# Cross-attention and eight dense experts on one core: Silu in the first pass, bursts of exponentials, f16 values in front

## The diff under test

In the first pass ScalarE computes Silu where it computed Tanh, and VectorE does one multiply for a hidden tile, not two; the passes behind it keep Tanh. The four exponentials of a sequence are then issued back to back in the first pass. In front, sequences 0 and 1 now use the column-tiled products of 16-bit parts that the other sequences use: the values are split in three parts by GpSimd for all sequences at once, and the probabilities in two. The normalised rows of chunk 1 move from GpSimd to ScalarE. Some transposes whose results are not used (warm) are put between TensorE's work in front. Scores and exponentials alternate between two PSUM banks each, the first sequence of a chunk starts three steps later in the pass, and the rows and queries of the next chunk are prepared about ten steps later.

```diff
-        OFF = (0, 9)
+        S_BANK = (SC_BANK, 7)
+        P_BANK = (SH_BANK, SC_BANK)
+        OFF = (3, 9)
...
+            for j in range(2):
+                pool.wait_ge(s_vsb, j + 1)
+                for a in range(2):
+                    n, c0 = 2 * j + a, 16 * a + DH * j
...
+                    pool.tensor_copy(value_block(v_part[0], j, a, c0), value_block(v_sb, j, a, 0)).then_inc(s_v1, 1)
+                    pool.wait_ge(s_v1, n + 1)
+                    pool.tensor_tensor(value_block(v_res, j, a, 0), value_block(v_sb, j, a, 0), value_block(v_part[0], j, a, c0), ALU.subtract).then_inc(s_vr, 1)
+                    pool.wait_ge(s_vr, n + 1)
+                    pool.tensor_copy(value_block(v_part[1], j, a, c0), value_block(v_res, j, a, 0)).then_inc(s_v2, 1)
+                    pool.wait_ge(s_v2, n + 1)
+                    pool.tensor_tensor(value_block(v_part[2], j, a, c0), value_block(v_res, j, a, 0), value_block(v_part[1], j, a, c0),
+                                       ALU.subtract).then_inc(s_v3, 1)
+            pool.wait_ge(s_v3, 4)
+            for r in range(R):
+                prob_low(0, r)
...
             for r in range(R):
                 exps(0, r, SH0_BANK[0][r])
+                high_part(0, r)
...
+                nc.scalar.activation(xn[:, t, :], x_sb[:, 4 + t, :], ACT.Identity, scale=rstd[:, 4 + t:5 + t], bias=shift1[:, t:t + 1]).then_inc(s_xn, 1)
...
+                if i < UN:
+                    nc.scalar.activation(sg[i % 2][:, :], ps[:, u % 2, :], ACT.Silu, scale=fac[:, g, 7:8]).then_inc(s_sg, 1)
+                else:
+                    nc.scalar.activation(sg[i % 2][:, :], ps[:, u % 2, :], ACT.Tanh, scale=fac[:, g, 0:1]).then_inc(s_sg, 1)
...
+                if c == 0 and 10 <= s < 12:
+                    high_part(b, 2 * (s - 10))
+                    high_part(b, 2 * (s - 10) + 1)
...
+            def all_exps(b):
+                for r in range(R):
+                    exps(b, r, P_BANK[r % 2])
...
+                    for b, s in pieces(c, k):
+                        if c == 0 and s == 9:
+                            all_exps(b)
...
+                if i < UN:
+                    dve.wait_ge(s_u, i + 1)
+                    nc.vector.scalar_tensor_tensor(out=h32[:, i % 4, :], in0=ps[:, 2 + u % 2, :], scalar=fac[:, i // FT // EA, 1:2],
+                                                   in1=sg[i % 2][:, :], op0=ALU.mult, op1=ALU.mult).then_inc(s_h, 1)
...
-            for r in range(R):
-                first_values(0, r)
...
+            warm(4, O_BANK[0])
             maxima_T(1, MT0_BANK)
+            pe.wait_ge(s_v3, 4)
+            warm(8, O_BANK[0])
+            values(0)
...
-                        if k == 14:
-                            pe.wait_ge(s_p, n_exp(CB * c + CB, R - 1))
+                        if k == 23:
+                            pe.wait_ge(s_p, n_exp(CB * c + CB + 1, R - 1))
                             rows_T(c + 2)
```

More of the change, by code:

```diff
@@ L86, in build @@
         k_rows = sb("k_rows", [P, R, B, LK], F32R)
-        v_first = sb("v_first", [P, CB, PAIRS, VC])
-        v_part = [sb(f"v_part{n}", [P, B - CB, PAIRS, 32], BF16) for n in range(3)]
+        v_part = [sb(f"v_part{n}", [P, B, PAIRS, 32], BF16) for n in range(3)]
         v_ones = sb("v_ones", [P, 2, 32], BF16)
@@ L323, in _, with value_block @@
             pool.wait_ge(s_vone, 5)
+            def value_block(tile, j, a, c0):
+                return tile[LK * j:LK * j + LK, :, :, :].rearrange("p b (g a) c -> p (b g) a c", a=2)[:, :, a, c0:c0 + DH]
+            for j in range(2):
+                pool.wait_ge(s_vsb, j + 1)
+                for a in range(2):
+                    n, c0 = 2 * j + a, 16 * a + DH * j
+                    if n > 0:
+                        pool.wait_ge(s_v3, n)
+                    pool.tensor_copy(value_block(v_part[0], j, a, c0), value_block(v_sb, j, a, 0)).then_inc(s_v1, 1)
[9 more added lines that the diff above has]
+                prob_low(0, r)
             add_bo(0)
             root(4, 8, 3)
-            for t in range(4):
-                norm_rows(1, t)
+            for r in range(R):
+                prob_low(1, r)
             root2(0)
+            root2(1)
             pool.wait_ge(s_kl, R)
             pool.wait_ge(s_mask, 2)
-            for h in range(2):
-                key_operand(2, h)
+            for b in range(CB, 2 * CB):
+                for h in range(2):
+                    key_operand(b, h)
             add_bo(1)
-            root2(1)
-            for h in range(2):
-                key_operand(3, h)
             def attention(b, s):
@@ L465, in _ @@
             first_rows_T(0)
+            first_rows_T(1)
             for j in range(2):
-                first_values(j)
-            first_rows_T(1)
+                values_copy(j)
             act.wait_ge(s_bq, 64)
@@ L482, in _ @@
                 exps(0, r, SH0_BANK[0][r])
+                high_part(0, r)
             for r in range(R):
                 shift_rows(1, r, MT0_BANK)
[L485 to L489, removed]
+            for r in range(R):
+                exps(1, r, SH0_BANK[1][r])
+                high_part(1, r)
             for r in range(R):
                 key_high(r)
-            out_T(1)
+            for t in range(4):
+                second_rows(t)
             rows_high(0)
[L494 to L498, removed]
             rows_T(1)
             query_high(1)
+            act.wait_ge(s_table, 1)
+            nc.scalar.activation(silu_c[:, :], half_c[:, :], ACT.Silu).then_inc(s_table, 1)
             act.wait_ge(s_fac, 1)
@@ L504, in _, with gate @@
             rows_high(1)
-            def gate_tanh(i, u):
+            def gate(i, u):
+                g = i % UN // FT // EA
                 act.wait_ge(s_g, i + 1)
                 if i >= 2:
-                    act.wait_ge(s_m, i - 1)
-                nc.scalar.activation(sg[i % 2][:, :], ps[:, u % 2, :], ACT.Tanh, scale=fac[:, i % UN // FT // EA, 0:1]).then_inc(s_sg, 1)
+                    if i - 2 < UN:
+                        act.wait_ge(s_h, i - 1)
+                    else:
+                        act.wait_ge(s_m, i - 1 - UN)
+                if i < UN:
+                    nc.scalar.activation(sg[i % 2][:, :], ps[:, u % 2, :], ACT.Silu, scale=fac[:, g, 7:8]).then_inc(s_sg, 1)
+                else:
+                    nc.scalar.activation(sg[i % 2][:, :], ps[:, u % 2, :], ACT.Tanh, scale=fac[:, g, 0:1]).then_inc(s_sg, 1)
             def high(i):
@@ L522, in first_experts_out, with attention @@
                 nc.scalar.activation(yA[:, :], ps[:, Y_BANK, :], ACT.Copy, scale=fac[:, 0, 2:3]).then_inc(s_ya, 1)
-            def attention(b, s):
+            def attention(b, s, c):
                 if s == 4:
@@ L527, in attention @@
                 if 7 <= s < 9:
[L528 to L531, removed]
+                    shift_rows(b, 2 * (s - 7), S_BANK[b % 2])
+                    shift_rows(b, 2 * (s - 7) + 1, S_BANK[b % 2])
+                if c > 0 and 9 <= s < 13:
+                    exps(b, s - 9, P_BANK[(s - 9) % 2])
                     high_part(b, s - 9)
+                if c == 0 and 10 <= s < 12:
+                    high_part(b, 2 * (s - 10))
+                    high_part(b, 2 * (s - 10) + 1)
                 if s == 22:
                     rows_high(b)
+            def all_exps(b):
+                for r in range(R):
+                    exps(b, r, P_BANK[r % 2])
             for c in range(NC):
@@ L538, in _ @@
                     i, e, u = c * UN + k, k // FT, k % FT
-                    gate_tanh(i, u)
+                    gate(i, u)
                     for b, s in pieces(c, k):
-                        attention(b, s)
+                        attention(b, s, c)
                     if c + 2 < NC:
-                        if k == 14:
+                        if k == 23:
                             rows_T(c + 2)
-                        if k == 16:
+                        if k == 25:
                             query_high(c + 2)
@@ L562, in _ @@
             nc.vector.memset(ctxT[DC:DC + 1, :, :, :], 1.0).then_inc(s_ones, 1)
[L563 to L566, removed]
             dve.wait_ge(s_ident, 1)
@@ L732, in _ @@
                 weights_max(e)
-            first_norm_out(0)
+            second_shift()
+            norm_out(0)
             weights_max(2)
@@ L840, in _ @@
                         weight_low(u - 1, e + 1)
-                    if c == 0 and k in (4, 5, 6, 7):
-                        dve.wait_ge(s_v2, 4)
-                        value_last(k % 4 // 2, k % 2)
-                    if c == 0 and k in (1, 3, 5, 7):
-                        weights_max(EA + k // 2)
+                    if c == 0 and k in (1, 2, 4, 5):
+                        weights_max(EA + (1, 2, 4, 5).index(k))
+                    if c == 0 and k == 6:
+                        weights_top(1)
                     if c == 0 and k == 8:
-                        weights_top(1)
```

(112 more changed lines are left out.)

218 lines of the change are left out of this document (79 added, 139 removed).

## The program it belongs to

```
# x (8, 256, 128), ctx (8, 64, 64), 16 heads of 8, 8 experts (all of them on every row)
q = layernorm(x) @ Wq + bq;  k = ctx @ Wk + bk;  v = ctx @ Wv + bv     # split in 16 heads
attn = softmax(q k^T / sqrt(8));  x = x + (attn v) @ Wo + bo
h = layernorm(x)
for e in range(8):
    acc += (silu(h @ Wg[e]) * (h @ Wu[e])) @ Wd[e]                      # 128 -> 512 -> 128
return x + acc
```

## Where the time went without the edit

| | before |
|---|---|
| median of 3 runs | 391.27 us (391.03 to 392.57) |
| profiled execution | 393.49 us, span 391.7 us |
| TensorE busy | 344.9 us (88%) |
| VectorE busy | 302.2 us (77%) |
| ScalarE busy | 235.9 us (60%) |
| GpSimd busy | 222.1 us (57%) |
| first gate matmul | 61.13 us |
| VectorE's sum of a pass, first and last start | 173.2 and 386.9 us |

### One profiled run, no edit

How to read it: one execution, slowest core, us unless ns; L and a number is a source line. 1 busy time by engine, 2 the same in 40 slices (tenths; PEclk the granted TensorE clock), 3 DMA queues, 4 the chain that set the end, 5 groups by cost and what they waited for, 6 DMA issues and landing times.

```text
span 391.7 us, 5669 instructions
## 1 busy us (share of the span) xinstructions
PE 344.9 (88%) x1911; PEld 182.7 (47%) x1911; DVE 302.2 (77%) x513; ACT 235.9 (60%) x428; POOL 222.1 (57%) x216
## 2 busy tenths in 40 slices
PE   8599952687888889799979998999999989999994
PEld 6489630342444434344535453445554544444441
DVE  7973474699999999789748878777789877777773
ACT  4624232565966976446957945469788455666661
POOL 6140240246794694546993976447749455565552
PEclk9955555788999999999999999999999999999999
DMA  3990001100000110000000100000000000000000
GB/s 85 341 347 20 1 0 34 47 1 1 0 3 5 38 41 2 0 2 28 1 2 23 42 18 0 1 29 0 2 1 3 0 2 8 20 2 0 3 0 27
DMA packets 13713, 11.51 MB, mean 29 GB/s; under 512 B 2674, under 2 KB 11636, under 8 KB 13684
## 3 DMA queue, kind: packets, MB, share of 16 engines
q1 hardware_dynamic: 13684, 11.15, 9.5%
HBM read 7.74 MB, written 1.05 MB: 22 GB/s over the span
## 4 chain that ended last, share of the span: by engine, by line
PE 35%; POOL 10%; issue 4%; DVE 2%; ACT 2%; POOLq 0%; DVEq 0%; ACTq 0%
PE ps L1048 11%; PE ps L1050 10%; PE ps L1049 10%; POOL hl L350 6%; POOL p_lo L305 2%; PE ps L944 1%; ACT sg L510 1%; DVE gated L787 1%; ACT hh L516 1%; POOL xn L288 1%; DVE yT L821 1%; PE ps L900 0%; ACT q_op L433 0%; PE ps L949 0%; DVE h L793 0%
## 5 line engine op out<-in xcount | busy, mean ns | idle before, releaser
L350 POOL TENSOR_TENSOR hl<-h,hh 128x512 f16<-128x512 f32 x128 | 149.4, 1168 | 129.2 <-ACT hh L516 128.6
L510 ACT ACTIVATE sg<-ps,fac 128x512 f32<-128x512 f32 x128 | 87.7, 685 | 88.1 <-PE ps L1050 87.3
L787 DVE SCALAR_TENSOR_TENSOR gated<-sg,ps 128x512 f32<-128x512 f32 x128 | 87.5, 683 | 43.3 <-ACT sg L510 42.9
L1048 PE MATMUL ps<-xh,w 128*128 128x512 f16 x256 | 99.1, 387 | 16.7 <-DVE q_lo L610 5.3
L1049 PE MATMUL ps<-xl,w 128*128 128x512 f16 x256 | 98.9, 386 | 0.0
L1050 PE MATMUL ps<-xh,w 128*128 128x512 f16 x256 | 98.7, 386 | 0.0
L793 DVE SCALAR_TENSOR_TENSOR h<-ps,gated 128x512 f32<-128x512 f32 x128 | 88.6, 692 | 11.7
L516 ACT CAST hh<-h 128x512 f16<-128x512 f32 x128 | 78.3, 612 | 14.7 <-DVE h L793 14.3
L1048 PE MATMUL ps<-hh,w 128*128 128x512 f16 x128 | 49.3, 385 | 3.7 <-ACT yA L522 1.4
L1048 PEld LDWEIGHTS ps<-xh,w 128*128 128x128 f16 x256 | 25.3, 99 | 53.3 <-issue 9.5
L1050 PE MATMUL ps<-hh,w 128*128 128x512 f16 x128 | 49.0, 383 | 0.0
(11 more groups left out here) (129 smaller groups left out, 387.1 us busy)
## 6 DMA issues: line engine op xcount, KB each, us to landing
w<-in_L_ffn_Wg SPq DMA_DIRECT2D x4, 512.0 KB, 8.4
w<-in_L_ffn_Wu SPq DMA_DIRECT2D x4, 512.0 KB, 8.6
w<-in_L_ffn_Wd SPq DMA_DIRECT2D x4, 512.0 KB, 8.9
q_op<-q_hi SPq DMA_DIRECT2D x48, 32.0 KB, 1.9
out_rows<-y_sb SPq DMA_DIRECT2D x4, 256.0 KB, 2.1
x_sb<-in_x SPq DMA_DIRECT2D x3, 256.0 KB, 7.2
q_op<-q_lo SPq DMA_DIRECT2D x24, 32.0 KB, 1.9
x_sb<-in_x SPq DMA_DIRECT2D x2, 128.0 KB, 2.3
```

Source lines behind the costliest of these rows:

```text
L350: pool.tensor_tensor(hl[i % 4][:, :], h32[:, i % 4, :], hh[i % 4][:, :], ALU.subtract).then_inc(s_hl, 1)
L510: nc.scalar.activation(sg[i % 2][:, :], ps[:, u % 2, :], ACT.Tanh, scale=fac[:, i % UN // FT // EA, 0:1]).then_inc(s_sg, 1)
L787: nc.vector.scalar_tensor_tensor(out=gated[i % 2][:, :], in0=sg[i % 2][:, :], scalar=1.0, in1=ps[:, u % 2, :], op0=ALU.add, op1=ALU.mult). ...
L1048: nc.tensor.matmul(dst, w16[:, m, e, cols], hi, start=start, stop=False)
```

## A guess before measuring

VectorE was taken to set the first pass's pace, and TensorE to bound the last two passes. Savings of 19 us (first pass), 5 (front) and 3 (second pass) made 27 off 391: 364 us, range 349 to 377.

## On the chip

The edit cost 0.96% of the run time.

| | before | after |
|---|---|---|
| median | 391.15 us (10 runs) | 394.66 us (10 runs) |
| ratio to before | | 1.0096 (95%: 1.0058 to 1.0133) |
| profiled execution | 393.49 us, span 391.7 | 393.27 us, span 391.5 |
| VectorE busy | 302.2 us | 284.8 us |
| ScalarE busy | 235.9 us | 246.8 us |

The change makes the kernel slower by about 1%, where 27 us less were forecast. One of the ten runs of the kernel before took 863.71 us and is not in the ratio.

The account below looks back on a forecast made before the run.

Parts of the forecast that it names:

- The step from busy time to the length of the first pass: First pass over the experts: with VectorE, ScalarE and TensorE at 72 to 86 us, 108 us becomes some 89, 19 less.
- 21.9 us of multiplies: First pass, VectorE: Silu removes one of two operations per hidden tile, 32 times 0.683 us, leaving about 72 us busy.
- That part was foreseen: Start of the first pass: most of TensorE's 6.2 us wait for the query operand goes, counted within the 19 us.
- The prediction's sum, 94 of 108 us on VectorE: First pass: VectorE, busy 94 of 108 us against TensorE 86, ScalarE 70 and GpSimd 63, sets the pace.
- 5 times 1.28 is 6.4 us: First pass, ScalarE: two bursts need four function-table loads, plus one for Tanh, bringing ScalarE to about 76 us.
- such stalls: First pass: ScalarE's bursts stall TensorE and VectorE as long as the multiply saved; with a 6 us front delay, about 397 us.
- The gain of perhaps 3 us in the second pass: Second pass: two PSUM banks for exponentials and scores give perhaps 3 us.
- The front's gain of 5 us: Before the first pass: column-tiled value products replace f32 ones of about 7 us per sequence; 5 us saved despite GpSimd's added work.
- little of it from the dummies: Front: the unused transposes contribute little of the 5 us saved there.

## Looking back

### Why the prediction was wrong

The forecast was 364 us, 27 below 391; measured were 394.66, ratio 1.0096 (1.0058 to 1.0133). The main cause: the time that the change freed on VectorE in the first pass was for the most part not what its tiles waited for, and the bursts of exponentials took back most of what was freed, so that the first pass beyond its first step went from 93.6 to 93.2 us only. And the second pass, where a gain of 3 was forecast, lost 8.2 us, 6.1 of them because GpSimd's operations now stand beside a short VectorE operation and keep it out.

**The step from busy time to the length of the first pass failed.** The prediction took 21.9 us of multiplies off VectorE, saw VectorE, ScalarE and TensorE at 72 to 86 us of work, and put the pass at 89 us where it was 108. The work came out about as reckoned: VectorE's busy time fell by 23.2 us, to 73.6, and ScalarE's rose to 73.9. But VectorE's idle time in the pass rose from 15.3 to 29.7 us, and the pass fell by 8.8 us only (112.1 to 103.3). Of that, 7.0 us are one step: from tile 0 to tile 1 it went from 9.6 to 2.6 us, since the attention no longer asks for the query operands before they are loaded. That part was foreseen and right.

What the multiplies were worth is shown by two edits of the changed kernel. With Tanh and two multiplies, and the exponentials spread over the tiles, the first pass took 98.6 us and the kernel 399.35; with Silu, spread in the same way and without table loads, 89.5 and 388.48. So the freed multiply is worth 9.1 us of the pass (10.9 by the medians), less than half of the 22. Most of the rest stays in the seventeen tiles 6 to 22: about 11.6 us of multiplies went there (an estimate from 0.683 each), and the gain is 1.4 us (50.7 to 49.3). ScalarE is busy for 90% or more in ten of them, and four, 13 to 16, take 11.1 us with Tanh and with Silu alike, ScalarE being busy for 10.7. The prediction's sum, 94 of 108 us on VectorE, was an average that showed VectorE as the busiest engine and not how close behind it ScalarE stands in single tiles.

**"5 times 1.28 is 6.4 us" of table loads, added to ScalarE's busy time, failed as a price.** The number of loads and their length were right, but they were added as if they could be done at any time. A load, four exponentials and a load are one block (1.28, 2.27 and 1.28 us); no gate starts for 6.1 us in the first burst, and VectorE, with nothing to multiply, waits 4.1 us. With the exponentials of the first pass computed as Silu and spread over the tiles, the kernel was 6.2 us faster (388.48 against 394.66) and its first pass 6.3, so that of Silu's 9.1 us in the pass only 2.8 were left. The prediction had named such stalls as what could make the kernel slower. The Trainium skill says, in ScalarE: Activation LUTs, section What ACT_TABLE_LOAD costs, that a switch of sets costs about 1283 ns for the load and 1380 ns for draining. By that the four loads of the two bursts would be an estimated 10.6 us. The trace agrees with the load (1.28 us) and not with the rest: between the cast that ends at 93.24 us and the exponential that starts at 94.55 us lie 1.31 us, load included.

**The gain of perhaps 3 us in the second pass failed: it lost 8.2.** The prediction looked at the two PSUM banks and not at what the shifted steps put beside each other. With the first sequence three tiles later and the bias addition at tile 23, VectorE's normalisation of the first sequence (tile 23) meets two key operands, the bias addition and the low parts on GpSimd. Its two operations, 0.59 us in front, took 5.75 us, TensorE stood 4.35 us, and after that stand its granted clock was the lower of its two levels (1.2 of 2.4 GHz): 0.72 and 0.85 over two stretches of 8 us, where the stretch before had 1.00. With the key operands and the addition moved out of the way, and nothing else, the normalisation took 2.54 us, the clock stayed at 1.00, the pass fell from 87.6 to 81.5 us and the kernel to 390.36 us. That is the clearest of the runs: 6.1 us in the pass, 4.3 by the medians. The Trainium skill says, in SBUF — State Buffer, section SBUF: two separate sides, that some VectorE operations (those in a two-port mode, or with two SBUF inputs beside a GpSimd operation that reads SBUF) share a pair of SBUF ports with GpSimd, that whoever starts first holds it for the whole instruction, and that the other "fully blocks". The trace agrees in that the normalisation, from SBUF to SBUF, ends right after a GpSimd operation; that it runs in such a mode, no run shows. The traces show more: VectorE can be kept out for a whole train. In the changed kernel and its six edits the first of the two operations ended here 0.08 or 0.09 us after the last GpSimd operation of the train, be it of two, three, five or six. It is not so everywhere. In the first pass of the same kernel VectorE got in after each of the same operations (2.17 us for its two), and in the kernel before too, beside an unbroken run (2.24 us). What makes the difference stays open.

**The front's gain of 5 us, "little of it from the dummies", was near in size in the trace (3.9 us) and wrong in its reason.** Without the unused transposes the kernel took 398.6 us, 3.9 more, and the first tile started at 65.4 us, later than the 62.6 of the kernel before. So by these traces the rest of the change in front costs time, 2.8 us, and the transposes pay for it; which of its parts costs it was not told apart. Nor is the gain steady: in five profiles with the same front the first tile started between 58.7 and 63.8 us.

The sum of the traces is then: front -3.9, query operands -7.0, rest of the first pass -0.4, second pass +8.2, third +2.5, last +0.1, together -0.5 where -27 was forecast. The medians differ by +3.5. The trace of before is 2.3 us above its median and that of after 1.4 below; if that lies in the front, where the profiles of the changed kernel differ most, the front gained about nothing (an estimate: tile 0 at 60.3 and 60.1 us), and the sum is +3.4. No run shows this. A range of 349 to 377 with 0.93 for faster gave no room to these failures; the engines had been priced by busy time alone.

What was tried and fell: that the second sequence's exponentials wait for the first one's value products. With the first sequence one tile earlier, so that these products come first, passes two and three fell by 1.9 and 1.5 us only, and the kernel rose to 399.9 us, because the first pass became 6.4 us longer: its first burst then waits for scale factors that VectorE has just worked out. Left open are the 2.1 us that the second pass still loses with GpSimd's operations moved, the 2.5 us of the third, and the split of the bursts' 6.2 us between loads and blocking. The two edits that gained, no bursts and GpSimd's operations moved, were not run together.

### What to carry to other kernels

Before an engine's freed time is taken off a stage, look at single steps of that stage: if another engine is full for the length of a step, the freed time becomes idle time there. A block that can't be broken, such as load, burst and load, is priced by how long its consumers stand, not by its share of busy time. When steps are moved in a schedule, list what now runs at the same time on VectorE and GpSimd over SBUF, since a short VectorE operation that is kept out there can hold up the other engines. And when two medians are compared, look whether the parts that no edit touched take the same time in both.

### What the runs showed of the hardware that was not expected

Two VectorE operations of 128x128 f32 from SBUF to SBUF took 5.75 us beside five back-to-back GpSimd operations, 2.54 beside two, 3.65 beside three and 6.87 beside six, against 0.59 undisturbed: at this one place of the program, in the changed kernel and all six edits, VectorE got in only when GpSimd's train had ended. At other places, beside the same operations, it got in after each, and the two took 2.17 us. Multiplies that read PSUM did not suffer: one that ran from 212.76 us beside two GpSimd operations took 0.69 us, as everywhere. And 52 transposes whose results nobody reads made a kernel 3.9 us faster, though they add work to TensorE: the granted clock between 30 and 50 us was 0.89 and 0.97 with them in one profile, 0.50 without them, and 0.50 and 0.84 in another profile with them.
